# A gated network on eight cores: high halves ahead of low ones, and the second tile's tail by segments

**Trace summary.** One profiled execution on the slowest core, in us unless ns is written; L12 is line 12 of the kernel. 1 busy time (PEld: TensorE's weight loads), 2 busy tenths in 40 slices (PEclk: granted clock), 3 DMA queues, 4 the chain that ended last, 5 costly groups with the idle time before them and its releaser, 6 DMA issues.

```text
span 183.2 us, 3107 instructions; the slowest of 8 cores (181.1 to 183.2 us)
## 1 busy us (share of the span) xinstructions
PE 170.7 (93%) x970; PEld 144.2 (79%) x970; DVE 137.9 (75%) x347; ACT 128.4 (70%) x324; POOL 79.3 (43%) x110
## 2 busy tenths in 40 slices
PE   7899999999999999999999999996988989999970
PEld 7877878888978888978898867996856758888840
DVE  6775977887887989896989787987688383555354
ACT  2467676887976887977887777758580489998471
POOL 2364256776477876557376526101475020000020
PEclk9999999999999999999999999999699999999999
DMA  4999704000023000000000000000000000000011
GB/s 75 285 259 338 287 6 167 4 0 2 0 45 131 2 0 0 2 4 0 0 0 4 0 0 2 4 0 5 0 0 0 0 0 4 0 0 0 0 59 58
DMA packets 2904, 7.97 MB, mean 43 GB/s; under 512 B 452, under 2 KB 1220, under 8 KB 2760
## 3 DMA queue, kind: packets, MB, share of 16 engines
q1 hardware_dynamic: 2744, 7.75, 13.9%
q10 hardware_dynamic: 144, 0.02, 0.1%
HBM read 7.25 MB, written 0.52 MB: 42 GB/s over the span
## 4 chain that ended last, share of the span: by engine, by line
PE 76%; DVE 8%; ACT 8%; DMA 3%; issue 2%; POOL 1%; SPq 0%; DVEq 0%; ACTq 0%; POOLq 0%
PE bank L909 9%; PE bank L912 8%; PE bank L592 8%; PE bank L698 4%; PE bank L648 4%; PE bank L699 4%; PE bank L707 4%; PE bank L676 4%; PE bank L621 4%; PE bank L623 4%; PE bank L622 4%; PE bank L580 3%; PE bank L657 3%; DMA wall<-wpack 3%; PE bank L615 2%
## 5 line engine op out<-in xcount | busy, mean ns | idle before, releaser
L340 POOL TENSOR_TENSOR hlo<-hf,hhi 127x256 fp32r<-127x256 f32 x28 | 20.6, 741 | 12.2 <-DVE hf L333 11.2
L459 ACT ACTIVATE bank<-bank 128x256 f32<-128x256 f32 x32 | 11.7, 365 | 12.5 <-PE bank L592 12.1
L528 POOL TENSOR_TENSOR wlo<-wall,whi 128x512 fp32r<-128x512 f32 (+1 forms) x12 | 14.3, 1194 | 13.7 <-ACT whi L438 13.7
L392 DVE SCALAR_TENSOR_TENSOR alo<-bank,ahi 128x512 fp32r<-128x512 f32 x32 | 19.7, 681 | 0.1
L592 PE MATMUL bank<-sq,ones 128*128 128x256 f32 x64 | 18.8, 396 | 0.5 <-ACT sq L453 0.4
L323 DVE TENSOR_TENSOR hhi<-xc,bank 127x256 fp32r<-127x256 f32 x32 | 13.4, 419 | 7.7 <-ACT bank L464 7.3
L501 ACT ACTIVATE ahi<-bank 128x512 fp32r<-128x512 f32 x32 | 16.5, 604 | 3.6 <-PE bank L707 3.6
L909 PE MATMUL bank<-ahi,fhi 128*128 128x512 f32 x40 | 16.1, 401 | 2.4 <-POOL alo L960 0.9
L698 PE MATMUL bank<-hhi,whi 128*128 128x256 f32 x64 | 17.2, 304 | 0.1
L621 PE MATMUL bank<-ahi,whi 128*128 128x256 f32 (+1 forms) x52 | 16.6, 318 | 0.0
L623 PE MATMUL bank<-alo,whi 128*128 128x256 f32 (+1 forms) x52 | 15.9, 306 | 0.0
(11 more groups left out here) (162 smaller groups left out, 499.7 us busy)
## 6 DMA issues: line engine op xcount, KB each, us to landing
fw<-fpack SPq DMA_DIRECT2D x1, 2816.0 KB, 15.3
wall<-wpack SPq DMA_DIRECT2D x3, 448.0 KB, 3.9
wall<-wpack SPq DMA_DIRECT2D x4, 320.0 KB, 6.3
xt<-x SPq DMA_DIRECT2D x2, 256.0 KB, 5.0
emb<-embed SPq DMA_DIRECT2D x2, 256.0 KB, 5.3
out<-ob SPq DMA_DIRECT2D x4, 128.0 KB, 1.8
wall<-wpack SPq DMA_DIRECT2D x1, 256.0 KB, 7.7
wall<-wpack SPq DMA_DIRECT2D x1, 192.0 KB, 5.2
```

The costliest lines, as they stand in the source:

```text
L340: engine.tensor_tensor(feats(hlo)[:, seg(s)], product, feats(hhi)[:, seg(s)], ALU.subtract).then_inc(lo_done[s], 1)
L392: dve.scalar_tensor_tensor(alo[:, m, tile(t)], bank(4 * t + m), 0.0, ahi[:, m, tile(t)], ALU.max, ALU.subtract).then_inc(rlo_done, 1)
L528: pool.tensor_tensor(wlo[:, l % 2, cols], wall[:, l % 2, cols], whi[:, l % 2, cols], ALU.subtract).then_inc(done, 1)
```

**Starting point.**

| | us |
|---|---|
| median of three runs | 186.33 |
| profiled execution, its own time | 184.9 |
| its span in the profile, slowest core | 183.2 |
| spans of the eight cores | 181.1 to 183.2 |

**Computes.**

```python
def _L0_ffn_ref(x, w1_w, w1_s, w2_w, w2_s, h1_w, h1_s, h2_w, h2_s, w3_w, w3_s):
    def _tlin(x, w, s):
        return jnp.einsum('bsi,oi->bso', x, w) * s
    h = jax.nn.silu(_tlin(x, w1_w, w1_s)) * _tlin(x, w2_w, w2_s)     # 128 -> 512
    h = jax.nn.gelu(_tlin(h, h1_w, h1_s), approximate=False)         # 512 -> 512
    h = jax.nn.gelu(_tlin(h, h2_w, h2_s), approximate=False)         # 512 -> 512
    return _tlin(h, w3_w, w3_s)                                      # 512 -> 128
x = L0_attn_x_in
x = x + _layernorm(_L0_attn_ref(_layernorm(x), ...))
x = x + _layernorm(_L0_ffn_ref(_layernorm(x), ...))
```

**Change tried.** Four things. Products with the high half are started behind the high half's own semaphore, and the wait for the low half stands ahead of the low product. Banks are waited for one at a time. The gate bank has its own semaphore, `gate_mm`, for ScalarE's silu, and `act_hidden` makes the high half first. In the second tile, the last block of the second hidden layer, the down product, and what follows are done by segments of 256 tokens; the table load for Ln and Exp moves behind the two copies of y. `XNT` takes bank 4 in place of bank 0 for the second segment.

```diff
-        FIN, XNT = (1, 2, 6, 7), (5, 0, 6, 7)
+        FIN, XNT = (1, 2, 6, 7), (5, 4, 6, 7)
...
+        def exact_hi(pe, out_ap, lo, w, xh, start):
             pe.matmul(out_ap, fhi[:, w], xh, start=start, stop=False)
             if lo is not None:
                 pe.matmul(out_ap, lo[:, w], xh, start=False, stop=False)
+
+        def exact_lo(pe, out_ap, w, xl, stop):
             return pe.matmul(out_ap, fhi[:, w], xl, start=False, stop=stop)
...
                 if m == 0:
-                    pe.wait_ge(xlo_done, SPT * (t + 1))
+                    pe.wait_ge(xhi_done, SPT * (t + 1))
...
-                for k, w0 in ((0, OG), (1, OU)):
-                    w = slice(w0 + m * P, w0 + (m + 1) * P)
-                    last = exact(pe, bank(gu_bank(t, m) + k), lo, w, hhi[:, tile(t)], hlo[:, tile(t)], True, True)
-                last.then_inc(gu_mm, 1)
+                gate, up = bank(gu_bank(t, m)), bank(gu_bank(t, m) + 1)
+                wg, wu = slice(OG + m * P, OG + (m + 1) * P), slice(OU + m * P, OU + (m + 1) * P)
+                exact_hi(pe, gate, lo, wg, hhi[:, tile(t)], True)
+                if m == 0:
+                    exact_hi(pe, up, lo, wu, hhi[:, tile(t)], True)
+                    pe.wait_ge(xlo_done, SPT * (t + 1))
+                exact_lo(pe, gate, wg, hlo[:, tile(t)], True).then_inc(gate_mm, 1)
+                if m > 0:
+                    exact_hi(pe, up, lo, wu, hhi[:, tile(t)], True)
+                exact_lo(pe, up, wu, hlo[:, tile(t)], True).then_inc(gu_mm, 1)
 
         def act_gated(t, blocks):
...
-                act.wait_ge(gu_mm, n + 1)
+                act.wait_ge(gate_mm, n + 1)
...
-        def pe_hidden(t, lo, w0, hi, low, lo_done, done, ks, blocks):
+        def pe_hidden(t, lo, w0, hi, low, hi_done, lo_done, done, ks, blocks, free=None):
...
             for k in ks:
-                pe.wait_ge(*lo_done(k))
-                for m in blocks:
-                    w = slice(w0 + k * HID + m * P, w0 + k * HID + (m + 1) * P)
-                    last = exact(pe, bank(4 * t + m), lo, w, hi[:, k, tile(t)], low[:, k, tile(t)], k == 0, k == KB - 1)
-                    if k == KB - 1:
-                        last.then_inc(done, 1)
+                pe.wait_ge(*hi_done(k))
+                if k < KB - 1:
+                    for m in blocks:
+                        if k == 0 and free is not None:
+                            pe.wait_ge(*free(m))
+                        exact_hi(pe, bank(4 * t + m), lo, cols(k, m), hi[:, k, tile(t)], k == 0)
+                    pe.wait_ge(*lo_done(k))
+                    for m in blocks:
+                        exact_lo(pe, bank(4 * t + m), cols(k, m), low[:, k, tile(t)], False)
+                else:
+                    for n, m in enumerate(blocks):
+                        exact_hi(pe, bank(4 * t + m), lo, cols(k, m), hi[:, k, tile(t)], False)
+                        if n == 0:
+                            pe.wait_ge(*lo_done(k))
+                        exact_lo(pe, bank(4 * t + m), cols(k, m), low[:, k, tile(t)], True).then_inc(done, 1)
 
         def pe_hidden1(t, lo, ks, blocks=range(KB)):
-            nc.tensor.wait_ge(gr_done, 2 if t == 0 else KB + 3 + blocks[-1] // 2)
+            def free(m):
+                return (gr_done if m % 2 else sg_done, KB * t + 2 * t + m // 2 + 1)
...
-                act.activation(g32[:, n % 4, :], bank(4 * t + m), ACT.Gelu, scale=scale)
-                act.activation(hi[:, m, tile(t)], bank(4 * t + m), ACT.Gelu, scale=scale).then_inc(done, 1)
+                act.activation(hi[:, m, tile(t)], bank(4 * t + m), ACT.Gelu, scale=scale).then_inc(hi_done, 1)
+                act.activation(g32[:, n % 4, :], bank(4 * t + m), ACT.Gelu, scale=scale).then_inc(done, 1)
+
+        TAIL = {2: 7, 3: 3}
+        YLAST = {2: 4, 3: 0}
+
+        def pe_hidden2_tail(s, lo):
+            pe = nc.tensor
+            if s == SEGS - 1:
+                pe.wait_ge(g2_done, KB)
+            for k in range(KB):
+                w = slice(OH2 + k * HID + (KB - 1) * P, OH2 + k * HID + KB * P)
+                last = exact(pe, bank(TAIL[s])[:, 0:SEG], lo, w, ghi[:, k, seg(s)], glo[:, k, seg(s)], k == 0, k == KB - 1)
+            last.then_inc(h2_mm, 1)
+
+        def act_hidden2_tail(s):
+            act = nc.scalar
+            act.wait_ge(h2_mm, 2 * KB + s - SPT)
+            act.wait_ge(g2lo_done, KB)
+            scale = vec[:, VH2 + KB - 1:VH2 + KB]
+            act.activation(ahi[:, KB - 1, seg(s)], bank(TAIL[s])[:, 0:SEG], ACT.Gelu, scale=scale).then_inc(g2hi_done, 1)
+            act.activation(g32[:, KB - 1, part(s)], bank(TAIL[s])[:, 0:SEG], ACT.Gelu, scale=scale).then_inc(g2_done, 1)
+
+        def dve_hidden2_tail(s):
+            dve = nc.vector
+            dve.wait_ge(g2_done, 2 * KB + s - SPT)
+            dve.tensor_tensor(alo[:, KB - 1, seg(s)], g32[:, KB - 1, part(s)], ahi[:, KB - 1, seg(s)], ALU.subtract).then_inc(g2lo_done, 1)
+
+        def pe_down_tail(s, lo):
+            pe = nc.tensor
+            o = bank(YLAST[s])[:, 0:SEG]
+            for k in range(KB):
+                w = slice(OD + k * D, OD + (k + 1) * D)
+                n = KB + k + 1 + (s - SPT if k == KB - 1 else 0)
+                pe.wait_ge(g2hi_done, n)
+                if k == 0 and s == SPT:
+                    pe.wait_ge(g2_done, KB + 1)
+                exact_hi(pe, o, lo, w, ahi[:, k, seg(s)], k == 0)
+                pe.wait_ge(g2lo_done, n)
+                last = exact_lo(pe, o, w, alo[:, k, seg(s)], k == KB - 1)
+            last.then_inc(y_mm, 1)
...
-            pe_hidden1(1, lo, range(2), range(2))
-            pe_hidden1(1, lo, range(2), range(2, KB))
+            for m in range(KB):
+                pe_hidden1(1, lo, range(2), range(m, m + 1))
...
-            pe_hidden2(1, lo, range(3, KB))
-            pe_down(1, lo)
+            pe_hidden2_tail(2, lo)
+            pe_hidden2_tail(3, lo)
+            pe_down_tail(2, lo)
+            pe_down_tail(3, lo)
             pe_out_tokens(2)
             pe_out_tokens(3)
...
-                act_hidden2(1, range(2, KB))
-                act.preload_act_table_set("natural_log_exp_and_others")
+                act_hidden2(1, range(2, 3))
+                act_hidden2_tail(2)
+                act_hidden2_tail(3)
                 act_y(2)
                 act_y(3)
+                act.preload_act_table_set("natural_log_exp_and_others")
                 act_ry(2)
                 act_ry(3)
...
-                dve_hidden_lo(1, ahi, alo, g2_done, g2lo_done, range(KB - 1))
-                dve_y_stats(0)
-                dve_hidden_lo(1, ahi, alo, g2_done, g2lo_done, range(KB - 1, KB))
+                dve_hidden_lo(1, ahi, alo, g2_done, g2lo_done, range(2))
+                dve_y_stats(0, 1)
+                dve_hidden_lo(1, ahi, alo, g2_done, g2lo_done, range(2, 3))
+                dve_hidden2_tail(2)
+                dve_hidden2_tail(3)
                 dve_out(0)
                 dve_out(1)
-                dve_y_stats(1)
+                dve_y_stats(2)
+                dve_y_stats(3)
```

More of the change, by code:

```diff
@@ L158, in encoder_ffn @@
         xn_done, xnt_mm, xhi_done, xlo_done = sems("xn_done xnt_mm xhi_done xlo_done")
-        gu_mm, sg_done, gr_done, grhi_done, grlo_done = *sems("gu_mm sg_done gr_done"), *(
+        gate_mm, gu_mm, sg_done, gr_done, grhi_done, grlo_done = *sems("gate_mm gu_mm sg_done gr_done"), *(
             [sem(f"{n}{m}") for m in range(KB)] for n in ("grhi_done", "grlo_done"))
-        h1_mm, g1_done, g1lo_done, h2_mm, g2_done, g2lo_done = sems("h1_mm g1_done g1lo_done h2_mm g2_done g2lo_done")
+        h1_mm, g1hi_done, g1_done, g1lo_done = sems("h1_mm g1hi_done g1_done g1lo_done")
+        h2_mm, g2hi_done, g2_done, g2lo_done = sems("h2_mm g2hi_done g2_done g2lo_done")
         y_mm, yf_done, yt_mm, yst_done, yag_done, vy_done, lny_done, ry_done, ob_done, stored = sems(
@@ L904, in dve_xlo @@
             dve.tensor_tensor(hlo[:, seg(s)], xnt(s), hhi[:, seg(s)], ALU.subtract).then_inc(xlo_done, 1)
-        def exact(pe, out_ap, lo, w, xh, xl, start, stop):
+        def exact_hi(pe, out_ap, lo, w, xh, start):
             pe.matmul(out_ap, fhi[:, w], xh, start=start, stop=False)
@@ L911, in exact @@
                 pe.matmul(out_ap, lo[:, w], xh, start=False, stop=False)
+        def exact_lo(pe, out_ap, w, xl, stop):
             return pe.matmul(out_ap, fhi[:, w], xl, start=False, stop=stop)
+        def exact(pe, out_ap, lo, w, xh, xl, start, stop):
+            exact_hi(pe, out_ap, lo, w, xh, start)
+            return exact_lo(pe, out_ap, w, xl, stop)
         def gu_bank(t, m):
@@ L946, in dve_gate @@
             dve.wait_ge(sg_done, n + 1)
+            dve.wait_ge(gu_mm, n + 1)
             after(dve, grlo_done[m], t)
@@ L960, in gate_lo, with cols @@
             engine.tensor_tensor(alo[:, m, tile(t)], g32[:, n % 4, :], ahi[:, m, tile(t)], ALU.subtract).then_inc(grlo_done[m], 1)
-        def pe_hidden(t, lo, w0, hi, low, lo_done, done, ks, blocks):
```

(47 more changed lines are left out.)

**Forecast.** TensorE was taken as full from 149.2 to 174.2 us, so only the network's two ends could give. Terms 0.5 + 0.9 + 1.4 = 2.8 us off 186.33 us gave 183.5 us, range 181.8 to 185.4.

**After the run.** The kernel now needs 1.7% less time.

In runs of both kernels side by side the changed kernel took 181.53 us (median of ten, 181.36 to 183.8) and the kernel before 185.07 us (median of ten). The ratio is 0.9825, with a 95% interval of 0.978 to 0.9871: 1.7% less, about 3.2 us. The profiled execution took 182.32 us, its slowest core 180.5 us.

The account below looks back on a forecast made before the run.

Parts of the forecast that it names:

- TensorE full for 25 us, nothing to gain there: Hidden layers, 149.2 to 174.2 us: TensorE busy 25.0 of 25.0 us, no product removed, so no gain there.
- The 0.9 us wait of TensorE for GpSimd's low half goes, but most of it comes back: Network start: high products first remove the 0.9 us wait, but the second tile's transposes then wait longer for xn.
- 0.5 us in the first tile, because the second silu starts two products earlier: First tile's gate: with its own semaphore the second silu, at 132.81 us before, starts about 0.5 us earlier.
- 0.9 us in the second tile, from high halves ahead of the low ones, a gate bank freed earlier and a bank opened behind the silu: Second tile, up to hidden layer one: these together gain 0.9 us, with nearly all of a 0.8 us wait gone.
- 1.4 us in the tail by segments, the table load ending last: Second tile's tail: one segment's passes run under the other's products; Ln at 178.0 instead of 179.35 us, 1.4 us gained.
- The strongest slower way, a longer pause that lowers the clock near 141 us: Lower clock costs about 1.5 us, gate yields nothing, tail gain is eaten: 188.3 us; slower by over 1% given 0.05.
- the load behind the copies for a risk to the gain: Tail: the 1.28 us table load, ending last at 178.0 us, could with VectorE's changed order eat the tail's gain.

**Why the prediction came close, and which steps failed.**

It forecast 2.8 us less, 183.5 us from 186.33 us. Measured were a ratio of 0.9825, about 3.2 us less, and a median of 181.53 us beside 185.07 us for the kernel before. The forecast range, 181.8 to 185.4 us, stood on the higher time of before: the measured ratio puts 186.33 us at 183.1 us, inside it, while the median itself, 181.53 us, lies just under it. On a core at full clock the network became 2.93 us shorter, on the cores at the lower clock level 3.15 and 3.27 us. The main cause is the tail of the second tile, 8.84 to 7.39 us, half of it; then the gate and bank waits of the second tile, 1.39 us; the first tile gave 0.09 us at the full clock. That 2.8 us stood so near 2.93 us is in part luck: at the full clock the term of the first tile was 0.4 us too large and that of the second 0.5 us too small.

**TensorE full for 25 us, nothing to gain there.** Right: it is at 22.00 us of 22.00 us between 146 and 168 us in the changed kernel, and the stretch from hidden layer one of the second tile to its last hidden block gave 0.13 us.

**The 0.9 us wait of TensorE for GpSimd's low half goes, but most of it comes back.** Right. The wait went, the wait for xn (the normed input that the second tile's transposes read) grew from 2.0 to 2.8 us, and with the low half put first again the first tile took 13.81 us against 13.84 us.

**0.5 us in the first tile, because the second silu starts two products earlier.** This step failed on the cores at full clock, seven of the eight before: it measured 0.09 us. The silu did start earlier, the first of them 3.32 us behind the first transpose in place of 3.75 us. From the second segment's transpose to the first gate high half, however, it was 4.11 us before and 4.01 us after. The chain of before named silu, high half, silu. It did not show that at the full clock the first gate product, gate times up on VectorE, had almost no room to start earlier: VectorE does it behind an operation of the final norm (u) of the fourth segment, which waits for a 0.70 us power on GpSimd, and the change moves neither. With the gate product put ahead of u in VectorE's order the first tile took 13.53 us, 0.3 us less; with ScalarE's silu put back behind gate and up products together it stayed at 13.84 us.

The chain had been read on the slowest core, the one of eight at the lower clock level, and there the step held. Products took 0.43 us ahead of the silu, VectorE, with u done, sat idle for 1.03 us until the first silu ended, and the silus decided. The second silu started 5.50 us behind the first transpose in place of 5.96 us, and the first tile took 14.75 and 14.88 us on the two cores at that level after the change, 15.20 us before; with the silu behind gate and up together again it took 15.22 us on both such cores. The prediction applied to every core what one core in a different state had shown.

**0.9 us in the second tile, from high halves ahead of the low ones, a gate bank freed earlier and a bank opened behind the silu.** Right mechanism, a term sized too small: from the fourth segment's transpose to the last hidden block it measured 0.16 + 1.10 + 0.13 = 1.39 us. I took TensorE's pause for the 0.8 us of the waits, but that counts from the modelled end of the last product. By starts, 147.94 to 149.15 us on the slowest core of before, the pause held 1.21 us where a product in a full stream takes 0.23 us, so 0.98 us was to be had. The first product behind a pause took 0.34 us in place of 0.23 us, and two such pauses went. With banks waited for in pairs and behind VectorE's product again 0.65 us came back, with the silu behind gate and up together 0.4 us.

**1.4 us in the tail by segments, the table load ending last.** Right, 1.45 us, and Ln (the first function of the output norm) starts 0.02 us after the load ends. High halves first, kept while the tail was put back whole, bring 0.23 us. Segments alone, with the load ahead of the copies, bring 0.55 us more, and the load behind the copies the last 0.67 us. With a whole tail the load's place changes nothing (8.61 us both ways), since there the load ends before the statistics do. The prediction took the load behind the copies for a risk to the gain; its place there is what lets the first segment's copy run early.

The Trainium skill, page "ScalarE: Activation LUTs", section "What ACT_TABLE_LOAD costs", puts a switch of tables at about 1283 ns for the load and about 1380 ns more for a drain. The trace agrees with the first, 1.28 us. It shows none of the second: the load starts 0.02 us after the copy's end and the next function 0.02 us after the load, and the measurement decides.

**The strongest slower way, a longer pause that lowers the clock near 141 us.** It did not occur. TensorE waited there twice, 0.49 and 0.70 us, and the clock in that stage was 1.00 on the slowest core. The 188.3 us given for this way is 2.0 us above 186.33 us, of which the prediction accounts for 1.5 us.

**What to carry to other kernels.**

A wait that vanishes from the busiest engine is worth only what the next join does not take back: here 0.9 us bought nothing, as the next transposes waited the longer for their input, and its chain ran through an operation on VectorE ordered behind an unrelated one. Before an earlier semaphore is counted as a gain, look at each operation of the chain for its second input and for its place in its engine's order, not only at the one the chain names. Before a chain of the slowest core is taken for all cores, compare that core's clock with the others': here an earlier silu was worth 0.3 to 0.45 us at the lower level and 0.1 us at the full one. Where a tail is cut into pieces so that one runs under the other, look again at whatever is fixed on the engine between them: a table load that was free in the whole tail cost 0.67 us of the pieces' gain until it moved.

**What the runs showed of the hardware.**

A core can run at the lower of TensorE's two levels, 1.2 GHz, where the network starts, while its neighbours, with the same instructions and the same waits ahead of them, stay at 2.4 GHz. In the profiled execution of before it was one core of eight (granted clock 0.50 from 128.6 to 132.0 us, after waits of 1.1 and 0.3 us), of after two, with the gate product ahead of u none. Such a core took 54.10 us for the network against 52.81 us before the change, and 50.95 us against 49.88 us after it. As the metric is the slowest core, this is part of the spread of the times. What picks the core, no run shows.

In the profiled execution of the changed kernel all eight cores were granted the full clock from 146 to 168 us, with TensorE busy for 22.00 of 22.00 us on each.

A product of 512 columns that followed a pause of TensorE took 0.31 to 0.34 us from its start to the next one's (kernel before, core 5, granted clock 1.00), where products in a full stream took 0.23 us.
